# Decoding NF4 weights in a two-layer attention and FFN kernel: seven squared factors in halves, or six ScalarE curves and six whole-tile VectorE terms

## The chip, the cores and the metric

The kernel runs on one core of one Trainium2 chip, as one launch. The metric is the device time of the whole program in microseconds (us), the median of the runs. PE is TensorE, ACT ScalarE, DVE VectorE, POOL GpSimd and SP SyncE, whose queue issues the DMAs.

## The reference

Four stages, each added to `x` (2 x 256 tokens x 512): a quantised product with the context, a feed-forward layer whose weights are NF4 codes, a grouped-query attention over context and latents, and a mixture of experts. The change concerns the second, and the attention's keys and values of the context are made beside it.

```
NF4_CODE = jnp.array([-1.0, -0.6961928009986877, ..., 0.7229568362236023, 1.0])      # 16 levels
def dequant_nf4(q, absmax, shape):
    w = NF4_CODE[q.reshape(-1)]
    w = w.reshape(-1, BLOCK) * absmax[:, None]          # BLOCK = 64
    return w.reshape(shape)
HD, M = (512, 1792)
g = jnp.einsum('bsh,mh->bsm', x, Wg)                    # Wg, Wu: M x HD; Wd: HD x M
u = jnp.einsum('bsh,mh->bsm', x, Wu)
h = jax.nn.silu(g) * u
return jnp.einsum('bsm,hm->bsh', h, Wd)
...
k = (kv @ Wk); v = (kv @ Wv)                            # kv: context, then latents
k = rms_norm(k, k_norm_w)
```

## The kernel before

The program is written by hand in engine order: each engine has its own list of instructions, executed in that order, and semaphores are all that joins them. There is no planner. An instruction that waits holds up everything behind it on its engine.

The 1792 hidden columns are cut into 14 **units** of 128. A unit's weights (gate, up and down, 3 x 512 columns) stand in one tile `w0[b]` of 128x1536 f32, in two buffers, `b = u % 2`. The codes come by DMA as int32 (`code_buf[b]`), the block scales as 128x1536 f32 (`absmax_buf[b]`).

**Decode.** The 16 levels are written as a product: `(code - 7) * absmax` times seven factors `(square + c)`. ScalarE's `squares` (L438) makes one square of the whole tile, 128x1536, into one of two `square_buf`; VectorE's `apply_factor` multiplies it in, by two instructions of 128x768 for each factor (L1054), after two that form the scaled code (L1045). So a unit costs 7 ScalarE and 16 VectorE instructions. Square f+2 waits until factor f is applied, as the buffers alternate. On VectorE the two halves of a factor don't depend on each other.

**Use.** On TensorE, `gate_up(u)` (L710: eight f32 products, which the trace shows as 16 instructions) waits for the whole unit; ScalarE's `activate_gate(u)` (L443) applies the silu to the gate; VectorE's `activate(u)` (L1119) forms `h0[b]`; `down(u)` (L717, four products, 8 in the trace) waits for it.

**Pairs.** `pair(i)` handles units 2i and 2i+1, and beside them one block of 128 context rows: values, keys, the keys' RMS norm, their transposition, and high and low f16 parts. Pair 0 and 1 are written out, 2 to 6 are a hardware loop. TensorE's order in a pair is: `gate_up(2i)`, half of the values of block i+1, `down(2i)`, the other half, `gate_up(2i+1)`, `transpose_keys(i)` (L733), `down(2i+1)`, `project_keys(i+1)`. The transposition waits for `norm_keys` (L464), for `values_hi` (ScalarE, L412) and for `values_lo` (VectorE, L1124), since it uses their PSUM banks. `project_keys` waits for `keys_hi` (ScalarE, L470) and `keys_lo` (VectorE, L1139). ScalarE and VectorE decode, in pair i, units 2i and 2i+1 of *their* count, which run ahead: ScalarE's first half makes unit 2i while it serves the silu of unit 2i-1, the second half makes unit 2i+1 while it serves the silu of unit 2i.

```
if n > 0:                                   # ScalarE, pair(i), first half
    squares(i, 0, range(0, 2))
    norm_keys(i - 1)
    values_hi(i, ctx_values(0, i), (KV0, KV1))
    squares(i, 0, range(2, 4))
    activate_gate(2 * i - 1)
    squares(i, 0, range(4, 5))
    keys_hi(i - 1, ctx_keys(0, i - 1), (KV0, KV1))
    squares(i, 0, range(5, NF))
```

The places of the other work between the decode's steps are thus set by the ranges in this list and by the `if f == ...` lines in VectorE's `pair`. The code before pair 0 (the **lead-in**) holds the quantised product, the splitting of the projection weights, and the decode of unit 0.

Of the kernel before, what the change touches and what calls it, by code (L numbers as in the profile page):

```python
# [17 lines left out]
P = 128  # L18
# [5 lines left out]
UNITS = FF // P  # L24
# [14 lines left out]
NF4_LEAD = 0.003969766543852396  # L39
NF4_FACTORS = [  # L40
    (-0.035814158618450165, 0.01144565548747778), (-3.722414255142212, 0.013174708932638168),
    (-0.4697154760360718, 0.1573619842529297), (-3.2984719276428223, 0.1701432317495346),
    (-1.0957497358322144, 0.33853575587272644), (-2.6926143169403076, 0.37515297532081604),
    (-1.9447404146194458, 0.3761288523674011)]
NF = len(NF4_FACTORS)
UNIT = 3 * D
HALF = UNIT // 2
# [27 lines left out]
def bass_xattn_ffn_two_layers(nc, x, ctx, ctx_t, quant, codes, absmax, wk, wv, wq, wo, norms,  # L75
# [6 lines left out]
    with ctxs:  # L82
# [46 lines left out]
        absmax_buf = [place(172, (UNIT,)), place(178, (UNIT,))]  # L129
        square_buf = [place(184, (UNIT,)), place(190, (UNIT,))]  # L130
# [27 lines left out]
        factor_b = small("factor_b", [P, NF])  # L158
# [58 lines left out]
        absmax_loaded = [sem("absmax_loaded0"), sem("absmax_loaded1")]  # L217
# [12 lines left out]
        codes_scaled, squares_ready, factors_applied = map(sem, ("codes_scaled", "squares_ready", "factors_applied"))  # L230
# [68 lines left out]
        def _(sp):  # L299
            def load_unit(i, b):  # L300
                u = 2 * i + b

                wait_past(sp, squares_ready, NF * (u - 1))
                row = bass.ds(u, 1)
                sp.dma_start(code_buf[b], codes[row, :, :].rearrange("a p n -> p (a n)")).then_inc(codes_loaded[b], 16)
                for half in range(2):
                    sp.dma_start(absmax_buf[b][half * (P // 2):(half + 1) * (P // 2), :],
                                 absmax[row, half, :].to_broadcast((P // 2, UNIT))).then_inc(absmax_loaded[b], 16)
# [7 lines left out]
            load_unit(0, 0)  # L316
# [7 lines left out]
            load_unit(0, 1)  # L324
            with sp.Fori(1, ITER) as i:
                for b in range(2):
                    load_unit(i, b)
# [37 lines left out]
            sp.wait_ge(factors_applied, 2 * NF * UNITS)  # L365
# [21 lines left out]
        def _(pool):  # L387
# [6 lines left out]
            for f, (b, _) in enumerate(NF4_FACTORS):  # L394
                pool.memset(factor_b[:, f:f + 1], b).then_inc(consts_ready, 1)
# [14 lines left out]
        def _(act):  # L410
# [19 lines left out]
            def squares(i, b, factors):  # L430

                u = 2 * i + b
                for f in factors:
                    if f == 0:
# [1056 lines left out]
```

## Time and profile before

| | |
|---|---|
| Median of 3 runs (lowest, highest) | 1064.22 us (1055.17, 1066.59) |
| The profiled execution | 1055.5 us, span 1053.1 us |
| Lead-in, up to the first `gate_up` | 0 to 73.95 us |
| Seven pairs | 73.95 to 323.24 us |
| Then | attention, from about 390 us, and experts |
| TensorE's granted clock, mean | 0.969 of full |

The span is the time from the first to the last instruction in the profile; the 2.4 us between it and the execution's time lie around it. Shares of busy time over the whole span mix stages with different limits, so the pairs are read by themselves.

### The profile page before, as it was taken

To read this page: it belongs to the slowest core of one execution; us is meant where nothing else is said; L and a number is where in the kernel's file an instruction comes from. 1 tells how busy PE (TensorE), PEld (TensorE's weight loads), DVE (VectorE), ACT (ScalarE), POOL (GpSimd) and SP (SyncE) were. 2 spreads that over 40 slices of the span, in tenths; PEclk is the share of its full clock that TensorE was granted. 3 is DMA by queue.
4 is the path that set the end of the run, shared out by engine and by line. 5 is a ranking of instruction groups with operands and counts; after the bars stand their busy time and mean duration, and the time that the engine had idled before them with its cause. 6 is when DMAs were issued, how large, how long until landed. Compare 5 with 4: busy or idle time off the path is not lost.

```text
span 1053.1 us, 14607 instructions
## 1 busy us (share of the span) xinstructions
PE 924.0 (88%) x4247; PEld 449.0 (43%) x4248; DVE 831.1 (79%) x1497; ACT 644.4 (61%) x910; POOL 216.8 (21%) x146
## 2 busy tenths in 40 slices
PE   1269998998897997899999999999999886899998
PEld 1134443443343454445454544545454433344443
DVE  6999999999986455587878788787878866777676
ACT  5458777777863556776667676767766842433331
POOL 0000000000000002544444444444444630000000
PEclk9679999999998998999999999999999998999999
DMA  7622423223210102977677766677568880223211
GB/s 261 219 60 60 120 60 105 74 73 106 60 33 7 61 1 31 192 130 157 138 153 155 148 126 157 130 163 145 120 114 160 189 221 8 91 91 114 95 30 40
DMA packets 221586, 115.83 MB, mean 110 GB/s; under 512 B 203632, under 2 KB 203632, under 8 KB 221552
## 3 DMA queue, kind: packets, MB, share of 16 engines
q1 hardware_dynamic: 221552, 115.41, 45.9%
q8 instruction: 17, 0.28, 0.1%
q14 instruction: 17, 0.14, 0.0%
HBM read 64.01 MB, written 1.05 MB: 62 GB/s over the span
## 4 chain that ended last, share of the span: by engine, by line
issue 62%; POOL 18%; PE 15%; DVE 3%; ACT 1%; DMA 0%; POOLq 0%; SPq 0%; DVEq 0%; ACTq 0%
POOL arena L406 18%; PE psum L662 15%; ACT arena L412 1%; DMA arena<-wo 0%; DVE arena L1368 0%; POOLq L405 0%; DVE arena L1289 0%; DVE bn L1020 0%; DVE arena L1374 0%; SPq L344 0%; DVE arena L1294 0%; DVE arena L1412 0%; DVE arena L1032 0%; DVE arena L1378 0%; ACT arena L644 0%
## 5 line engine op out<-in xcount | busy, mean ns | idle before, releaser
L662 PE MATMUL psum<-arena 128*128 128x512 f16 x2640 | 606.5, 383 | 65.8 <-DVE arena L1112 19.4
L662 PEld LDWEIGHTS psum<-arena 128*128 128x128 f16 (+1 forms) x2640 | 255.0, 98 | 388.9 <-issue 87.4
L406 POOL TENSOR_TENSOR arena<-arena 128x768 f16<-128x768 f32 x128 | 215.3, 1682 | 640.7 <-ACT arena L412 640.7
L412 ACT ACTIVATE arena<-arena 128x768 f16<-128x768 f32 (+2 forms) x212 | 193.0, 925 | 91.9 <-DVE arena L1374 68.8
L609 ACT ACTIVATE arena<-psum,neg_max,rq_now 128x768 f32<-128x768 f32 x128 | 126.7, 990 | 116.7 <-DVE neg_max L1271 114.2
L438 ACT ACTIVATE arena<-arena,factor_b 128x1536 f32<-128x1536 int32 x98 | 153.9, 1572 | 71.2 <-DVE arena L1054 69.4
L1054 DVE SCALAR_TENSOR_TENSOR arena<-arena 128x768 f32<-128x768 f32 x196 | 175.8, 952 | 1.7 <-ACT arena L438 1.2
L1262 DVE TENSOR_REDUCE row_max<-psum 128x1 f32<-128x768 f32 x128 | 122.1, 954 | 67.5 <-PE psum L865 67.3
L864 PE MATMUL psum<-arena 128*128 (+1 forms) x384 | 133.4, 383 | 2.7 <-ACT arena L609 2.6
L710 PE MATMUL psum<-arena 128*128 128x512 f32 x224 | 102.0, 609 | 11.6 <-DVE arena L1172 8.2
L412 ACT ACTIVATE arena<-psum 128x512 f32 (+3 forms) x126 | 71.5, 584 | 66.1 <-PE psum L662 45.3
L865 PE MATMUL psum<-arena 128*128 (+1 forms) x384 | 105.4, 275 | 0.0
L1289 DVE SCALAR_TENSOR_TENSOR arena<-psum,inv_sum,arena 128x512 f32<-128x512 f32 x128 | 95.4, 746 | 10.2 <-PE psum L662 7.9
L710 PEld LDWEIGHTS psum<-arena 128*128 128x128 f32 x224 | 43.1, 195 | 64.4 <-issue 57.0
L717 PE MATMUL psum<-arena 128*128 128x512 f32 x112 | 54.8, 635 | 12.6 <-DVE arena L1119 12.6
L1294 DVE SCALAR_TENSOR_TENSOR arena<-arena 128x1536 f16<-128x1536 f32 x20 | 35.6, 1780 | 37.2 <-ACT arena L412 37.2
L864 PEld LDWEIGHTS psum<-arena 128*128 (+1 forms) x384 | 40.3, 105 | 47.0 <-ACT arena L609 4.9
L1368 DVE SCALAR_TENSOR_TENSOR arena<-psum,combine,arena 128x512 f32<-128x512 f32 x80 | 54.3, 743 | 0.0
L865 PEld LDWEIGHTS psum<-arena 128*128 (+1 forms) x384 | 37.7, 98 | 14.4 <-issue 0.3
L717 PEld LDWEIGHTS psum<-arena 128*128 128x128 f32 x112 | 21.5, 200 | 38.1 <-issue 22.1
L808 PEld LDWEIGHTS psum<-ones,arena 128*128 128x128 f32 x256 | 34.4, 196 | 4.7
L1216 DVE SCALAR_TENSOR_TENSOR arena<-arena 128x1024 f16<-128x1024 f32 x16 | 20.1, 1256 | 14.6 <-ACT arena L412 14.6
(118 smaller groups left out, 600.5 us busy)
## 6 DMA issues: line engine op xcount, KB each, us to landing
arena<-experts SPq DMA_DIRECT2D x20, 768.0 KB, 4.4
arena<-codes SPq DMA_DIRECT2D x14, 768.0 KB, 5.0
arena<-absmax SPq DMA_DIRECT2D x28, 384.0 KB, 6.9
arena<-wq SPq DMA_DIRECT2D x8, 1024.0 KB, 6.1
arena<-wo SPq DMA_DIRECT2D x16, 512.0 KB, 4.7
arena<-ctx SPq DMA_DIRECT2D x2, 1024.0 KB, 11.6
arena<-ctx_t SPq DMA_DIRECT2D x1, 2048.0 KB, 17.5
arena<-wv SPq DMA_DIRECT2D x1, 2048.0 KB, 21.9
```

The costliest lines, as they stand in the source:

```text
L406: pool.tensor_tensor(lo, probs[n % 2], hi, ALU.subtract).then_inc(probs_split, 1)
L412: nc.scalar.activation(o, i, ACT.Copy, scale=scale).then_inc(done, 1)
L438: nc.scalar.activation(square_buf[(NF * b + f) % 2], code_buf[b], ACT.Square, scale=0.25, bias=factor_b[:, f:f + 1]).then_inc(squares_read ...
L609: nc.scalar.activation(probs[n % 2], SCORE[n % 2], ACT.Exp, scale=rq_now[:, h * TT + s:h * TT + s + 1], bias=neg_max[:, n % 4:n % 4 + 1], ...
L662: m = nc.tensor.matmul(o, lhs(a, k), rhs(b, k), start=first and n == 0, stop=last and n == total - 1)
L710: m = nc.tensor.matmul(o, w0[b][:, c + k * P:c + (k + 1) * P], xnT32[:, k, :], start=k == 0, stop=k == KD - 1)
L717: m = nc.tensor.matmul(DOWN[t], h0[b][:, t * P:(t + 1) * P], w0[b][:, 2 * D:3 * D], start=first, stop=True, skip_group_check=True)
L864: nc.tensor.matmul(o[:, 0:CTX], q, key_head(KTc[kb], g, b * CTX, CTX), start=p == 0, stop=p == parts - 1)
L865: m = nc.tensor.matmul(o[:, CTX:KEYS], q, key_head(KTl[kb], g, b * (KEYS - CTX), KEYS - CTX), start=p == 0, stop=p == parts - 1)
L1054: vec.scalar_tensor_tensor(w0[b][:, r], square_buf[(NF * b + f) % 2][:, r], NF4_FACTORS[f][1], w0[b][:, r], ALU.add, ALU.mult)\
L1262: m = step.did(vec.tensor_reduce(row_max[:, c], SCORE[n % 2], AX, ALU.max))
L1289: vec.scalar_tensor_tensor(x_res[:, s, :], PROJ[h % 2], inv_sum[:, c:c + 1], x_res[:, s, :], ALU.mult, ALU.add)\
```

## The change

The levels are now written as a sum and product of six curves, which ScalarE makes of the code, or of another curve: `a` and `b` (squares of a line in the code), `bend` (an absolute value of a line in the code), `aa` (a square made of `a`), `b1` and `b0` (squares made of `b`). VectorE's `combine_term` joins them by six instructions, each over the whole 128x1536:

| d | what it does | waits for |
|---|---|---|
| 0 | bend_buf = max(bend, floor) + a | curve `bend` |
| 1 | bend_buf = max(aa, floor) + bend_buf | curve `aa`, term 0 |
| 2 | w0[b] = (b1 + c) * w0[b] (holding b0) | curve `b0` |
| 3 | w0[b] = (bend_buf + c) * w0[b] | term 2 |
| 4 | w0[b] = max(b1, floor) + w0[b] | term 3 |
| 5 | w0[b] = (w0[b] + c) * absmax | term 4, the scales |

Curve `b` is written into `w0[b]` itself, `b0` over it. So ScalarE, at `b`, now waits for `down` of two units earlier; before, VectorE waited for it at its first instruction of the unit. The curve buffers stand once, not twice. `absmax_buf` stands once as well, and its load is issued when the unit before is decoded, in SP's queue ahead of the next codes.

The six curves take the places of the seven squares in `pair`, and the six terms those of the seven factors:

```diff
@@ ScalarE @@
+                order = FIRST_ORDER if isinstance(u, int) and u == 0 else CURVE_ORDER
+                last_reader = {"a": 1, "aa": 2, "bend": 4, "b1": 5}
...
+                    if name in last_reader and (not isinstance(u, int) or u > 0):
+                        act.wait_ge(terms_combined, TERMS * (u - 1) + last_reader[name])
+                    if name == "b":
+
+                        wait_past(act, down_done, u - 1)
...
-                    squares(i, 0, range(0, 2))
+                    curves(i, 0, range(0, 2))
                     norm_keys(i - 1)
                     values_hi(i, ctx_values(0, i), (KV0, KV1))
-                    squares(i, 0, range(2, 4))
+                    curves(i, 0, range(2, 4))
                     activate_gate(2 * i - 1)
-                    squares(i, 0, range(4, 5))
+                    curves(i, 0, range(4, 5))
                     keys_hi(i - 1, ctx_keys(0, i - 1), (KV0, KV1))
-                    squares(i, 0, range(5, NF))
-                squares(i, 1, range(0, 3))
+                    curves(i, 0, range(5, NC))
+                curves(i, 1, range(0, 3))
                 if n > 0:
                     copy_keys(i)
-                squares(i, 1, range(3, 4))
+                curves(i, 1, range(3, 4))
                 activate_gate(2 * i)
-                squares(i, 1, range(4, NF))
...
@@ VectorE @@
-                    for f in range(NF):
-                        apply_factor(i, 0, f)
-                        if f == 0:
+                    for d in range(TERMS):
+                        combine_term(i, 0, d)
+                        if d == 0:
                             values_lo(i, ctx_values(0, i), ctx_values(1, i), (KV0, KV1))
-                        if f == 2:
+                        if d == 3:
                             activate(2 * i - 1, 1)
-                        if f == 4:
+                        if d == 4:
                             keys_lo(i - 1, ctx_keys(0, i - 1), ctx_keys(1, i - 1), (KV0, KV1))
...
-                    apply_factor(i, 1, f)
-                    if f == 3:
+                    combine_term(i, 1, d)
+                    if d == 3:
                         activate(2 * i, 0)
...
@@ the waiting side, with CURVE_ORDER = ("a", "b", "aa", "bend", "b1", "b0") @@
+                if curve is not None:
+                    dve.wait_ge(curves_ready, NC * u + order.index(curve) + 1)
...
@@ SP @@
                 for b in range(2):
-                    load_unit(i, b)
+                    load_absmax(2 * i + b - 1)
+                    load_codes(i, b)
+            load_absmax(UNITS - 1)
```

In the lead-in unit 0 has its own order (`FIRST_ORDER`: a, bend, aa, b, b1, b0): `a` and `bend` stand ahead of the copies of the quantised x, where one square stood, and `b0` stands behind `values_hi(0)`.

ScalarE, second half of the loop's pair, before. L438 is a square, L412 copies the projected keys, L458 squares them, L443 is the silu of unit 2i:

```order
L438 ACTIVATE arena<-arena,factor_b 128x1536 [waits factors_applied]
L412 ACTIVATE arena<-psum 128x512 [waits k_transposed,k_projected] x2
L458 ACTIVATE arena<-arena 128x1024 [waits k_copied]
L72 ISA
L438 ACTIVATE arena<-arena,factor_b 128x1536 [waits factors_applied]
L443 ACTIVATE arena<-psum 128x512 [waits gate_done]
L72 ISA
L438 ACTIVATE arena<-arena,factor_b 128x1536 [waits factors_applied]
```

And of the change. L462 is a curve, here `b`, `aa`, then `bend`; L467 is the silu; the last row is `b1` and `b0`:

```order
L462 ACTIVATE arena<-arena,curve_b 128x1536 [waits down_done]
L458 ISA [waits terms_combined]
L462 ACTIVATE arena<-arena,curve_b 128x1536 [waits curves_ready]
L422 ACTIVATE arena<-psum 128x512 [waits k_transposed,k_projected] x2
L482 ACTIVATE arena<-arena 128x1024 [waits k_copied]
L453 REGISTER_ALU
L462 ACTIVATE arena<-arena,curve_b 128x1536 [waits terms_combined]
L467 ACTIVATE arena<-psum 128x512 [waits gate_done]
L453 REGISTER_ALU
L460 REGISTER_ALU [waits terms_combined]
L462 ACTIVATE arena<-arena,curve_b 128x1536 [waits curves_ready] x2
```

The two curves that terms 2 to 5 read stand behind the silu, which waits for `gate_done`.

VectorE at the same place, before: L1054 is half a factor (factor 3 here), L1119 is `activate`, the other rows belong to the keys' norm:

```order
L994 TENSOR_SCALAR k_t<-k_v 128x8 [waits dve_step]
L1054 SCALAR_TENSOR_TENSOR arena<-arena 128x768 [waits factors_applied,squares_ready]
L1054 SCALAR_TENSOR_TENSOR arena<-arena 128x768 [waits factors_applied]
L1119 SCALAR_TENSOR_TENSOR arena<-psum,arena 128x512 [waits up_done,gate_activated]
L997 TENSOR_SCALAR k_r<-k_t 128x8 [waits dve_step]
```

And of the change: L1074 is a term, first 2 and later 3, L1146 the reduction of the keys' squares, L1137 is `activate`:

```order
L1074 SCALAR_TENSOR_TENSOR arena<-arena 128x1536 [waits curves_ready]
L1145 REGISTER_ALU
L1146 TENSOR_REDUCE k_ss<-arena 128x8 [waits k_squared]
L66 ISA
L1149 TENSOR_SCALAR k_v<-k_ss 128x8 [waits dve_step]
L66 REGISTER_ALU
L1015 TENSOR_SCALAR k_t<-k_v 128x8 [waits dve_step]
L1074 SCALAR_TENSOR_TENSOR arena<-arena 128x1536 [waits terms_combined]
L1137 SCALAR_TENSOR_TENSOR arena<-psum,arena 128x512 [waits up_done,gate_activated]
```

`activate` stays in its place behind the decode step numbered 3, but the step numbered 2 ahead of it now waits for the last curve of the unit.

## Rows read from the trace of the kernel before

**Rows 1.** Page, part 1: engine, busy us (share of the span), instructions

```profile
PE 924.0 (88%) x4247; PEld 449.0 (43%) x4248; DVE 831.1 (79%) x1497; ACT 644.4 (61%) x910; POOL 216.8 (21%) x146
```

**Rows 2.** Page, part 5: groups by line; busy us, mean ns of one

```profile
L438 ACT ACTIVATE arena<-arena,factor_b 128x1536 f32<-128x1536 int32 x98 | 153.9, 1572 | 71.2 <-DVE arena L1054 69.4
L1054 DVE SCALAR_TENSOR_TENSOR arena<-arena 128x768 f32<-128x768 f32 x196 | 175.8, 952 | 1.7 <-ACT arena L438 1.2
...
L1294 DVE SCALAR_TENSOR_TENSOR arena<-arena 128x1536 f16<-128x1536 f32 x20 | 35.6, 1780 | 37.2 <-ACT arena L412 37.2
```

**Rows 3.** Windows, pair 0 and 5: length; busy us PE, PEld, DVE, ACT, POOL; PEclk, DMA, GB/s

```profile
73.90:110.30 36.40, 35.15 (x104) 15.75 (x105) 34.02 (x44) 26.99 (x28) 0.00 (x0) 0.92 0.29 80
258.10:295.20 37.10, 32.68 (x106) 14.47 (x105) 35.05 (x52) 28.95 (x31) 0.00 (x0) 1.00 0.20 54
```

**Rows 4.** Timeline of TensorE, one pass: start, duration, [idle before it <-releaser]

```profile
258.19 7.03 PE L710 MATMUL psum<-arena 128*128 128x512 f32 x16
265.06 2.75 PE L662 MATMUL psum<-arena 128*128 128x512 f16 x12
267.66 3.70 PE L717 MATMUL psum<-arena 128*128 128x512 f32 x8
271.19 2.75 PE L662 MATMUL psum<-arena 128*128 128x512 f16 x12
274.66 7.13 PE L710 MATMUL psum<-arena 128*128 128x512 f32 x16 [0.71 <-DVE arena L1054]
281.63 1.04 PE L733 MATMUL psum<-ident,arena 128*128 128x128 f32 x8
285.19 3.70 PE L717 MATMUL psum<-arena 128*128 128x512 f32 x8 [2.52 <-DVE arena L1119]
290.07 5.34 PE L662 MATMUL psum<-arena 128*128 128x512 f16 x24 [1.18 <-DVE arena L1139]
295.25 7.03 PE L710 MATMUL psum<-arena 128*128 128x512 f32 x16
```

**Rows 5.** Timeline of ScalarE and VectorE in the same pass

```profile
263.52 1.22 DVE L1128 TENSOR_REDUCE k_ss<-arena 128x8 f32<-128x1024 f32 x1
...
264.86 0.58 ACT L443 ACTIVATE arena<-psum 128x512 f32<-128x512 f32 x1
...
265.33 3.28 ACT L438 ACTIVATE arena<-arena,factor_b 128x1536 f32<-128x1536 int32 x2
266.92 0.68 DVE L1119 SCALAR_TENSOR_TENSOR arena<-psum,arena 128x512 f32<-128x512 f32 x1
...
276.12 2.43 ACT L464 ACTIVATE arena<-arena,k_r 128x128 f32<-128x128 f32 x8
...
278.46 1.05 ACT L412 ACTIVATE arena<-psum 128x512 f32 x2
...
279.30 1.29 DVE L1124 SCALAR_TENSOR_TENSOR arena<-psum,arena 128x512 f32 x2 [1.14 <-ACT arena L412]
...
285.78 1.25 ACT L470 ACTIVATE arena<-psum,w_qk 128x512 f32 x2
```

**Rows 6.** Timeline of the lead-in and the first gate_up

```profile
22.11 2.02 ACT L412 ACTIVATE arena<-psum 128x512 bf16<-128x512 bf16 x4
...
60.70 1.06 ACT L412 ACTIVATE arena<-psum 128x512 f16<-128x512 f32 x2
...
67.27 1.83 DVE L1054 SCALAR_TENSOR_TENSOR arena<-arena 128x768 f32<-128x768 f32 x2 [1.20 <-ACT arena L438]
...
72.57 1.28 DVE L1172 COPY arena<-psum 128x512 f32<-128x512 f32 x2
...
73.95 9.97 PE L710 MATMUL psum<-arena 128*128 128x512 f32 x16 [8.16 <-DVE arena L1172]
```

**Rows 7.** Timeline of TensorE after a wait

```profile
136.96 5.40 PE L717 MATMUL psum<-arena 128*128 128x512 f32 x8 [2.54 <-DVE arena L1119]
```

**Rows 8.** Windows: the same place; PEclk is the granted clock

```profile
137.80:141.80 4.00, 4.00 (x7) 1.54 (x5) 4.00 (x6) 3.85 (x4) 0.00 (x0) 0.58 0.00 0
```

More of the change, by code:

```diff
@@ L128, in bass_xattn_ffn_two_layers @@
         code_buf = [place(160, (UNIT,), i32), place(166, (UNIT,), i32)]
[L129 to L130 removed]
+        absmax_buf = place(172, (UNIT,))
+        a_buf, bend_buf, aa_buf, b1_buf = place(178, (UNIT,)), place(184, (UNIT,)), place(190, (UNIT,)), place(198, (UNIT,))
         gate_act = place(196, (TOK,))
@@ L157, in bass_xattn_ffn_two_layers @@
         ones = small("ones", [P, 1])
-        factor_b = small("factor_b", [P, NF])
+        curve_b = small("curve_b", [P, NC])
         quant_in = small("quant_in", [P, 4])
@@ L393, in _ @@
             pool.memset(combine[:, :, 0:SHARED], INV).then_inc(consts_ready, 1)
-            for f, (b, _) in enumerate(NF4_FACTORS):
-                pool.memset(factor_b[:, f:f + 1], b).then_inc(consts_ready, 1)
+            for f, (_, b) in enumerate(CURVES.values()):
+                pool.memset(curve_b[:, f:f + 1], b).then_inc(consts_ready, 1)
             step.wait()
@@ L428, in _, with curves @@
             ctx_to_quants(1)
[L430 removed]
+            def curves(i, b, which):
                 u = 2 * i + b
[L433 to L439 removed]
+                order = FIRST_ORDER if isinstance(u, int) and u == 0 else CURVE_ORDER
+                source = {"a": code_buf[b], "b": code_buf[b], "bend": code_buf[b], "aa": a_buf, "b1": w0[b], "b0": w0[b]}
+                target = {"a": a_buf, "b": w0[b], "bend": bend_buf, "aa": aa_buf, "b1": b1_buf, "b0": w0[b]}
+                last_reader = {"a": 1, "aa": 2, "bend": 4, "b1": 5}
+                for j in which:
+                    name = order[j]
+                    if name == "a":
+                        act.wait_ge(codes_loaded[b], 16 * (i + 1))
+                    if name in last_reader and (not isinstance(u, int) or u > 0):
+                        act.wait_ge(terms_combined, TERMS * (u - 1) + last_reader[name])
+                    if name == "b":
+                        wait_past(act, down_done, u - 1)
+                    if name == "aa":
+                        act.wait_ge(curves_ready, NC * u + order.index("a") + 1)
+                    if name in ("b1", "b0"):
+                        act.wait_ge(curves_ready, NC * u + order.index("b") + 1)
+                    f = CURVE_ORDER.index(name)
+                    nc.scalar.activation(target[name], source[name], ACT.Abs if name == "bend" else ACT.Square, scale=CURVES[name][0],
+                                         bias=curve_b[:, f:f + 1]).then_inc(curves_ready, 1)
             def activate_gate(u):
@@ L495, in _ @@
                 copy(x_qT[:, k, :], bank[4 + k][:, 0:TOK // 2].bitcast(bf16), 1.0, x_qT_ready)
-            squares(0, 0, range(1, 2))
             act.wait_ge(ctxT_loaded, 16)
@@ L500, in _ @@
                 copy(ctxT[0][:, k, :], ctxT32[:, k, :], 1.0, ctxT_hi)
-            squares(0, 0, range(2, 3))
+            curves(0, 0, range(2, 3))
             act.wait_ge(wv_loaded, 16)
@@ L507, in _ @@
                 copy(w_k[0][:, k, :], wk32[:, k, :], WSCALE, wk_hi)
-            squares(0, 0, range(3, 5))
+            curves(0, 0, range(3, 5))
             values_hi(0, ctx_values(0, 0), (KV0, KV1))
-            squares(0, 0, range(5, 6))
+            curves(0, 0, range(5, NC))
             copy_keys(0, banks=(GATE, UP))
-            squares(0, 0, range(6, NF))
             for k in range(0, KD, 2):
@@ L1161, in pair @@
                 run(norm)
-            for f in range(1, 4):
-                apply_factor(0, 0, f)
+            for d in range(1, 4):
+                combine_term(0, 0, d)
             values_lo(0, ctx_values(0, 0), ctx_values(1, 0), (KV0, KV1))
-            for f in range(4, NF):
-                apply_factor(0, 0, f)
+            for d in range(4, TERMS):
+                combine_term(0, 0, d)
             run(key_rms(0))
```

93 lines of the change are left out of this document (46 added, 47 removed).

## The prediction

> **What bounds the kernel now.** The busy line [rows 1] comes first, and misleads: over the whole span TensorE is busy 88% and VectorE 79%, but the change lives in 249 us of seven pairs, so I cut the windows there, one for each pass of `pair` [rows 3]. Pair 5 takes 37.1 us; VectorE is busy 35.05 of them, TensorE 32.68, ScalarE 28.95. VectorE is nearly full. Then the timeline of TensorE in that pass [rows 4], since all three engines meet there. It stands still three times: 0.71 us ahead of `gate_up(2i+1)` (the decode is late), 2.52 ahead of `down(2i+1)` (`h` is late), 1.18 ahead of `project_keys` (`keys_lo` is late). All three end with VectorE. From 258.19 to 295.25 are 37.06 us, less 4.41 of waits is 32.6 us, below which a pair can't go. So 4.4 us a pair are to be had, and any wait of TensorE that the change makes longer is paid in full, as its list is fixed.
>
> **What the change takes away.** *VectorE.* 32 instructions of 768 columns leave each pair. One takes 0.952 us [rows 2], but in pairs they overlap a little: 35.05 us of busy time hold 32 of about 0.88. That is 28.2 us. In come 12 of 1536 columns. The nearest row is L1294, the same operation at that width with an f16 output: 1.78 us [rows 2]. Two halves one after the other would bound it above at 1.90, and 1.76 (twice 0.88) is about what the overlapped pairs take, so I keep 1.78: 21.4 us, 6.8 us less a pair. *ScalarE.* 14 instructions of 1.572 us become 12, 3.1 us less; their width is that of before, and `bend` as an absolute value I price as a square. The list of ScalarE shows one table load ahead of all this in both programs, so none is added. The codes' and scales' DMAs have the same bytes.
>
> **What it adds: new places to wait.** Before, factor f needed only square f, and squares ran ahead. Now term 2 needs `b0`, the last of the six curves, and terms 3 to 5 follow it. `activate`, which TensorE waits for, stands behind term 3. I walk through one pair, time 0 being the start of `gate_up(2i)` (258.19 in the trace).
>
> *First half.* TensorE finishes the gate half-way through its 7.03 us [rows 4], at 3.5. ScalarE gives the silu, 0.5 until its next start, and then `b1` and `b0`, together 3.28 us as two squares take now [rows 5]: 7.3. VectorE has done terms 0 and 1 and stands at term 2: 7.3 to 9.0. Then the reduction of the keys' squares and two small steps, 1.65 from its start at 263.52 to the factor behind it (`activate` follows at 266.92, one factor later) [rows 5]: 10.7. Term 3: 12.4. `activate`, 0.68 and 0.06 of passing on: 13.1. TensorE wants `down(2i)` at 9.4 (267.66 less 258.19 is 9.47). **Wait 3.7 us**, where there was none. What is queued behind it: `down`, the second half of the values, `gate_up(2i+1)`, which so starts at 19.3 and ends at 26.2. Terms 4 and 5 are done at about 17.9, so the old wait of 0.71 is gone.
>
> *Between.* ScalarE has made `a` of the next unit and stands at `b`, behind the new wait for `down(2i)`, which ends at 16.7; `b` to 18.2. The keys' rstd is ready at about 18.4. `norm_keys` 2.43: 20.9. `values_hi` 1.05: 21.9 [rows 5]. `aa` and `bend` 3.1: 25.0. Only now can VectorE do term 0, and `values_lo` stands behind it: 26.8, and 1.29 more [rows 5]: 28.1. The transposition waits for `values_lo` and was due at 26.2. **Wait 1.9 us**, new.
>
> *Second half.* The transposition runs 28.1 to 29.1. `keys_hi` 1.25 [rows 5], of which the first half starts a little early: 29.9. `b0` stands behind `keys_hi`: 31.5. Term 2, term 3: 35.0. `activate` and passing on: 35.8. `down(2i+1)` was due at 29.1. **Wait 6.7 us**, for 2.52 before. `keys_lo` is done 3.1 later, under the 3.7 of `down(2i+1)`, so the old 1.18 goes.
>
> Sum: 32.6 + 3.7 + 1.9 + 6.7 = 44.9 us a pair, for 37.06. The walk closes on itself: in the next pair `bend` of unit 2i+3 ends just as the next gate does, behind `project_keys` and the copies of the keys, and nothing else arrives later. The scales' load is no term. It is issued when the unit before is decoded (17.9) and read at about 39; codes and scales take far less than that now.
>
> **Lead-in.** ScalarE makes `a` and `bend` ahead of the copies that start at 22.11 [rows 6]: 1.57 us later. VectorE has 3.6 us of halves before that place and now one term, and stands waiting for TensorE; following it through the two products I get 1.3 us late at the layer norm. Then VectorE works without a gap up to unit 0's terms. Term 2 needs `b0`, which ScalarE makes behind `values_hi(0)`. That copy starts at 60.70 now [rows 6], so `b0` comes at about 62, while VectorE is through with term 1 at 58.8: 3.4 us lost, the same size as what unit 0 saves (from 14 halves, with a wait of 1.20 among them, to five terms). VectorE reaches the copy at 72.57 [rows 6] at about 74.2. Lead-in: +1.6 us.
>
> **Sum, at the clock as it is.** Pair 0 takes 36.4 us [rows 3], with 1.18 of wait in it, 35.2 without; its waits come to 2.7 (TensorE is slower at its start, so `h` is less late), 1.8 and 6.7: 46.4, +10.0. Pairs 1 to 5: 5 x 44.9 less the 184.9 us from 110.35 to 295.25: +39.6. Pair 6 has no next keys; its wait ahead of `down` is 3.7 instead of 0.71 ahead of `gate_up`: +3.0. With the lead-in +54.2. Attention and experts are not touched.
>
> **TensorE's clock.** A wait of 2.54 us was enough once for the next `down` to take 5.40 us [rows 7] instead of 3.70 [rows 4], at a granted clock of 0.58 over those 4 us, most of it at 1.2 GHz [rows 8]. After the 8.16 us of idle ahead of the first `gate_up` that took 9.97 us [rows 6] instead of 7.03. So a fall costs 1.7 to 2.9 us. Of the five waits of about 2.5 us in the pairs two were followed by one. For the six of 6.7 us, with 1.9 more just ahead, I expect one each time, at 2.6: 15.6 us. The seven of 2.7 to 3.7 us lie between; I take five falls at 1.85: 9.2. Together 24.8 us. This is on the path, as TensorE's work sets everything in the walk.
>
> The row of 5.40 us says that a short wait can be enough. The Trainium skill, TensorE: Matmul & The Clock Gate, What's actually happening, puts it as "the default state is throttled, and activity releases the throttle". By that rule each of the long waits would be answered by a fall, as I take it; without any fall the sum would be the 54.2 us above.
>
> **The number.** 1055.5 (the profiled execution) + 54.2 + 24.8 = 1134.5 us. That execution lies 8.7 us below the median of the three runs and next to the lowest, so I add half of the distance: 1139 us.
>
> **The rivals.** *Faster: VectorE's load is the limit.* VectorE is the fullest engine in the pairs [rows 3] and all three waits end with it [rows 4]. If 6.8 us less of work a pair emptied them, six pairs would fall to 32.6 us, the lead-in would gain 4.5 us less the 1.3, and the kernel would take 1055.5 - 6 x 4.4 - 0.7 - 3 = 1025 us. It decides from the point at which `b0` is ready before VectorE wants it, that is if ScalarE ran more than about 4 us ahead at the silu. Against it: ScalarE's list has `b1` and `b0` behind the silu and `b0` behind `keys_hi`, and both of those wait for TensorE. The Trainium skill, Trace Analysis, Optimizing Scalar/DVE Operations, has both sides: grouping into larger operations helps where the engine is saturated, and where engines cause bubbles on others, breaking instructions up may let work finish sooner. The first would give the 1025 us. The waits in rows 4 are bubbles on TensorE, and by the second the whole-tile terms between `b0` and `activate` (3.5 us, twice a pair) are the price. *Slower without the clock:* the waits of the walk, hardly a fall: 1055.5 + 54.2, with half of the offset 1114 us. *A fall for the long waits only:* 1055.5 + 54.2 + 15.6 + 4 = 1129 us. *The walk overrates:* `b0`'s wait is partly hidden, for instance if ScalarE's curves overlap more; the first two waits halve (-2.8 us a pair) and few clocks fall: about 1098 us. *Nothing visible:* the lighter load and the later `b0` cancel, 1064 us; that needs the 6.7 and 3.7 us both to be wrong.
>
> **How the numbers follow.** The forecast, falls after most waits, 0.45; falls after the long waits only, 0.22; none, 0.12; the walk overrates, 0.08; worse than the forecast, every fall at its highest and attention disturbed, above 1158 us, 0.05; nothing visible 0.03; faster 0.05. About 1% is what a measurement of this kernel can tell from no change. Faster by more than that 0.05, within 0.03, slower 0.92. The range leaves out the last three and part of the overrated walk: 1104 to 1158 us.
>
> **What the profile of the changed kernel would show.** Passes of `pair` 45 to 50 us long, VectorE busy about 29 us of each. TensorE idle ahead of `down(2i+1)` by 6 to 7 us and ahead of `down(2i)` by 3 to 4, both released by `activate`, and ahead of the transposition by about 2. VectorE idle ahead of terms, released by ScalarE's curves, where it had 1.2 us of that in the whole trace [rows 2]. ScalarE idle ahead of `b`, released by `down`. Granted clock in the pairs below 0.95. I am wrong if passes are near 33 us, if TensorE's longest wait in a pair is under 4 us, or if the pairs are as walked and the clock stays full.

## The result, and the profile after

| | before | changed |
|---|---|---|
| Median (lowest, highest), 4 runs each | 1059.7 us (1054.6, 1066.6) | 1126.7 us (1125.6, 1130.1) |
| Profiled execution, span | 1055.5, 1053.1 | 1130.1, 1127.7 |
| TensorE's granted clock, mean | 0.969 | 0.933 |

The ratio is 1.063, with a 95% interval of 1.055 to 1.071: the change makes the kernel 6.3% slower. The time was forecast at 1139 us, within 1104 to 1158.

The busy line and the two groups of the decode, from the page of the changed kernel; they answer to [rows 1, 2]. L1074 is `combine_term`, L462 is `curves`; the last numbers are the engine's idle time ahead of the group, and what ended it.

```profile
PE 947.5 (84%) x4248; PEld 458.6 (41%) x4248; DVE 779.1 (69%) x1357; ACT 621.2 (55%) x896; POOL 216.4 (19%) x145
...
L1074 DVE SCALAR_TENSOR_TENSOR arena<-arena 128x1536 f32<-128x1536 f32 x84 | 147.4, 1755 | 129.8 <-ACT arena L462 128.7
...
L462 ACT ACTIVATE arena<-arena,curve_b 128x1536 f32<-128x1536 f32 (+1 forms) x84 | 128.1, 1567 | 104.8 <-PE psum L738 104.8
```

The change does what it says. VectorE has 52 us less to do and ScalarE 23. But VectorE now stands idle for 129.8 us ahead of its terms, where it had 1.7 us ahead of its factors [rows 2], and ScalarE 104.8 us ahead of its curves. Now the timeline of TensorE in one pass of `pair`, as in [rows 4]:

```profile
216.81 7.03 PE L731 MATMUL psum<-arena 128*128 128x512 f32 x16
223.68 2.75 PE L683 MATMUL psum<-arena 128*128 128x512 f16 x12
229.62 5.40 PE L738 MATMUL psum<-arena 128*128 128x512 f32 x8 [3.19 <-DVE arena L1137]
234.85 2.75 PE L683 MATMUL psum<-arena 128*128 128x512 f16 x12
237.44 7.03 PE L731 MATMUL psum<-arena 128*128 128x512 f32 x16
246.09 1.09 PE L754 MATMUL psum<-ident,arena 128*128 128x128 f32 x8 [1.61 <-DVE arena L1142]
253.85 5.66 PE L738 MATMUL psum<-arena 128*128 128x512 f32 x8 [6.67 <-DVE arena L1137]
259.35 5.34 PE L683 MATMUL psum<-arena 128*128 128x512 f16 x24
264.53 4.03 PE L731 MATMUL psum<-arena 128*128 128x512 f32 x9
```

A pass takes 47.7 us (216.81 to 264.53) for 37.06. The three waits of before are gone or grown: nothing ahead of `gate_up(2i+1)` (L731 at 237.44) and of `project_keys` (L683 at 259.35), 3.19 us ahead of `down(2i)`, 1.61 ahead of the transposition (L754), 6.67 ahead of `down(2i+1)`. These three repeat to a hundredth or two in every pass from 1 to 5.

ScalarE and VectorE in the same pass, as in [rows 5]. L467 is the silu, L1137 `activate`, L1142 `values_lo`:

```profile
220.20 3.55 DVE L1074 SCALAR_TENSOR_TENSOR arena<-arena 128x1536 f32<-128x1536 f32 x2 [9.39 <-ACT arena L462]
...
220.45 0.60 ACT L467 ACTIVATE arena<-psum 128x512 f32<-128x512 f32 x1 [0.28 <-PE psum L731]
...
220.94 4.50 ACT L462 ACTIVATE arena<-arena,curve_b 128x1536 f32<-128x1536 f32 x3
...
227.21 1.75 DVE L1074 SCALAR_TENSOR_TENSOR arena<-arena 128x1536 f32<-128x1536 f32 x1
228.88 0.68 DVE L1137 SCALAR_TENSOR_TENSOR arena<-psum,arena 128x512 f32<-128x512 f32 x1
...
235.05 1.58 ACT L462 ACTIVATE arena<-arena,curve_b 128x1536 f32<-128x1536 int32 x1 [9.62 <-PE psum L738]
...
239.83 3.03 ACT L462 ACTIVATE arena<-arena,curve_b 128x1536 f32<-128x1536 f32 x2
...
242.89 1.76 DVE L1074 SCALAR_TENSOR_TENSOR arena<-arena 128x1536 f32<-128x1536 f32 x1 [8.23 <-ACT arena L462]
...
244.57 1.28 DVE L1142 SCALAR_TENSOR_TENSOR arena<-psum,arena 128x512 f32 x2
...
248.04 3.03 ACT L462 ACTIVATE arena<-arena,curve_b 128x1536 f32<-128x1536 f32 x2
249.65 3.55 DVE L1074 SCALAR_TENSOR_TENSOR arena<-arena 128x1536 f32<-128x1536 f32 x2 [2.13 <-ACT arena L462]
253.12 0.68 DVE L1137 SCALAR_TENSOR_TENSOR arena<-psum,arena 128x512 f32<-128x512 f32 x1
```

Read from the end backwards. `down(2i+1)` at 253.85 waits for `activate` at 253.12, that for terms 2 and 3 (249.65), those for `b0`, the first of the two curves at 248.04, and that stood behind `keys_hi`, which ScalarE could make only when the transposition (246.09) had run. VectorE was idle for 2.13 us ahead of term 2. Further up, `b` at 235.05 waited 9.62 us for `down(2i)`, and so `bend` comes late, term 0 (242.89) after 8.23 us of idle time, and `values_lo` behind it. In the first half the three curves from 220.94, behind the silu at 220.45, are `b1`, `b0` and the next unit's `a`; term 3 starts at 227.21, `activate` at 228.88, `down(2i)` at 229.62.

The windows tell of the clock. Columns as in [rows 3]; PEclk is the third from the right:

```profile
75.10:121.60 46.50, 36.64 (x104) 16.17 (x105) 24.69 (x20) 22.45 (x26) 0.00 (x0) 0.87 0.25 71
216.81:264.53 47.72, 36.25 (x106) 15.86 (x104) 27.23 (x31) 25.58 (x29) 0.00 (x0) 0.86 0.24 65
229.60:235.00 5.40, 5.38 (x9) 2.21 (x10) 4.79 (x12) 0.00 (x0) 0.00 (x0) 0.68 0.00 0
253.80:259.40 5.60, 5.55 (x9) 2.38 (x10) 4.65 (x4) 0.00 (x0) 0.00 (x0) 0.64 0.00 0
```

Pass 3 has a granted clock of 0.86, and the two stretches under `down` 0.68 and 0.64: part of each at 1.2 GHz. TensorE stood still before both.

The lead-in, for [rows 6]:

```profile
23.80 2.01 ACT L422 ACTIVATE arena<-psum 128x512 bf16<-128x512 bf16 x4
...
28.29 0.75 DVE L1110 TENSOR_SCALAR arena<-psum,qp 128x512 f32<-128x512 f32 x1 [1.44 <-PE psum L717]
...
62.00 3.55 DVE L1074 SCALAR_TENSOR_TENSOR arena<-arena 128x1536 f32<-128x1536 f32 x2 [3.24 <-ACT arena L462]
...
75.13 9.69 PE L731 MATMUL psum<-arena 128*128 128x512 f32 x16 [8.33 <-DVE arena L1190]
```

The copies of the quantised x (L422 at 23.80) start 1.7 us later, VectorE waits 1.44 us for the product behind them at 28.29, and 3.24 us for `b0` at 62.00. The first `gate_up` starts 1.2 us later than before.

### The profile page after: what moved, and what is told of

Its sections match the earlier page's. It is cut to its first block, busy times and chain, and to the rows that moved or that the text cites. A ratio compares the mean times of both kernels' runs of the same rounds, so it can differ in the third digit from the quotient of the medians.

```text
span 1127.7 us, 14252 instructions
## 1 busy us (share of the span) xinstructions
PE 947.5 (84%) x4248; PEld 458.6 (41%) x4248; DVE 779.1 (69%) x1357; ACT 621.2 (55%) x896; POOL 216.4 (19%) x145
## 4 chain that ended last, share of the span: by engine, by line
issue 64%; POOL 17%; PE 14%; DVE 3%; ACT 1%; DMA 0%; POOLq 0%; SPq 0%; DVEq 0%; ACTq 0%
POOL arena L416 17%; PE psum L683 14%; ACT arena L422 1%; DMA arena<-wo 0%; DVE arena L1386 0%; POOLq L415 0%; DVE bn L1041 0%; DVE arena L1307 0%; SPq L354 0%; DVE arena L1392 0%; DVE arena L1312 0%; DVE arena L1430 0%; DVE arena L1053 0%; DVE arena L1396 0%; ACT arena L665 0%
## 5 line engine op out<-in xcount | busy, mean ns | idle before, releaser
L683 PE MATMUL psum<-arena 128*128 128x512 f16 x2640 | 610.8, 385 | 60.8 <-DVE arena L1130 19.7
L683 PEld LDWEIGHTS psum<-arena 128*128 128x128 f16 (+1 forms) x2640 | 256.9, 99 | 384.8 <-issue 84.3
L422 ACT ACTIVATE arena<-arena 128x768 f16<-128x768 f32 (+2 forms) x212 | 193.0, 925 | 81.0 <-DVE arena L1392 58.9
L1074 DVE SCALAR_TENSOR_TENSOR arena<-arena 128x1536 f32<-128x1536 f32 x84 | 147.4, 1755 | 129.8 <-ACT arena L462 128.7
L462 ACT ACTIVATE arena<-arena,curve_b 128x1536 f32<-128x1536 f32 (+1 forms) x84 | 128.1, 1567 | 104.8 <-PE psum L738 104.8
L738 PE MATMUL psum<-arena 128*128 128x512 f32 x112 | 73.0, 813 | 60.8 <-DVE arena L1137 60.8
L422 ACT ACTIVATE arena<-psum 128x512 f32 (+3 forms) x126 | 72.3, 585 | 92.5 <-PE psum L683 71.7
L731 PE MATMUL psum<-arena 128*128 128x512 f32 x224 | 101.1, 605 | 8.3 <-DVE arena L1190 8.3
L738 PEld LDWEIGHTS psum<-arena 128*128 128x128 f32 x112 | 28.1, 263 | 99.3 <-DVE arena L1137 65.9
L731 PEld LDWEIGHTS psum<-arena 128*128 128x128 f32 x224 | 43.4, 194 | 58.9 <-issue 57.1
L654 ACT ACTIVATE arena<-psum 128x512 f32<-128x512 f32 x20 | 11.9, 596 | 44.9 <-PE psum L683 44.9
```

The costliest lines, as they stand in the source:

```text
L422: nc.scalar.activation(o, i, ACT.Copy, scale=scale).then_inc(done, 1)
L462: nc.scalar.activation(target[name], source[name], ACT.Abs if name == "bend" else ACT.Square, scale=CURVES[name][0], bias=curve_b[:, f:f + ...
L683: m = nc.tensor.matmul(o, lhs(a, k), rhs(b, k), start=first and n == 0, stop=last and n == total - 1)
L731: m = nc.tensor.matmul(o, w0[b][:, c + k * P:c + (k + 1) * P], xnT32[:, k, :], start=k == 0, stop=k == KD - 1)
L738: m = nc.tensor.matmul(DOWN[t], h0[b][:, t * P:(t + 1) * P], w0[b][:, 2 * D:3 * D], start=first, stop=True, skip_group_check=True)
L1074: vec.scalar_tensor_tensor(o, in0, scalar, in1, op0, op1).then_inc(terms_combined, 1)
```

## The experiments

Two theories were set against each other first. **A, the places:** TensorE waits because `b1`, `b0` and `bend` stand behind work that itself waits for TensorE, and `activate` and `values_lo` stand behind the terms that need them. **B, the width:** a whole-tile instruction holds up what stands behind it. Each group of runs has its own runs of the kernel before, so ratios are given beside the times.

**Halves.** Back to two VectorE instructions for each term; the counts that other engines wait for are doubled, and `activate` stays behind both halves of term 3:

```diff
-                vec.scalar_tensor_tensor(o, in0, scalar, in1, op0, op1).then_inc(terms_combined, 1)
+                for c in range(2):
+                    r = slice(c * HALF, (c + 1) * HALF)
+                    if d in (1, 3, 4, 5):
+                        dve.wait_ge(terms_combined, 2 * (TERMS * u + d - 1) + c + 1)
+                    vec.scalar_tensor_tensor(o[:, r], in0[:, r], scalar, in1[:, r], op0, op1).then_inc(terms_combined, 1)
```

> Each of the six terms is made by two VectorE instructions of 128x768, as the factors were, the halves independent of each other; all else is the changed kernel. Theory A (the places of the curves): TensorE waits because curve b0 stands behind the silu and behind keys_hi; the halves change nothing in that, 168 instructions at about 0.88 us each take what 84 at 1.757 take, so the time stays at 1127 us within 4 us, a pass of pair at 47.7 us. Theory B (the width: a whole-tile instruction holds up activate and values_lo behind it): two halves let the dependent chains overlap, passes shrink by 1.5 us or more, and the kernel comes to 1117 us or less.

Measured: 1127.6 us, ratio 1.066 (1.063 to 1.070), an interval that overlaps the changed kernel's. TensorE's waits, from its timeline:

```profile
230.73 5.40 PE L738 MATMUL psum<-arena 128*128 128x512 f32 x8 [3.38 <-DVE arena L1139]
...
247.27 1.09 PE L754 MATMUL psum<-ident,arena 128*128 128x128 f32 x8 [1.68 <-DVE arena L1144]
255.05 5.43 PE L738 MATMUL psum<-arena 128*128 128x512 f32 x8 [6.69 <-DVE arena L1139]
```

3.38, 1.68 and 6.69 us, those of whole tiles or slightly more, and a pass takes 47.8 us, where B asked for 1.5 us less. B's forecast fails, and the overlap of halves gives nothing in these places: the group of terms is busy 151.6 us as halves and 147.4 as wholes. This run leaves `activate` behind both halves; that a whole tile in front of it need not hold it up is shown by the reordered kernel below.

**b0 ahead of the keys.** ScalarE alone, one place:

```diff
-                    curves(i, 0, range(4, 5))
+                    curves(i, 0, range(4, NC))
                     keys_hi(i - 1, ctx_keys(0, i - 1), (KV0, KV1))
-                    curves(i, 0, range(5, NC))
```

> One line of ScalarE's list moves: in the first half of a pair, curve b0 stands ahead of keys_hi instead of behind it. Theory A: b0 comes about 2.6 us earlier there, of which TensorE's wait ahead of down(2i+1) gives back what is not taken by terms in front: 6.67 us becomes about 4.8, the other two waits (3.19 and 1.62) stay. Six pairs give 11 us: 1116 us. If the falls of the clock after that wait went too, 8 us more. Theory B: no change of more than 2 us, since the widths are the same.

Measured: 1110.0 us, ratio 1.050 (1.047 to 1.053).

```profile
222.47 3.70 PE L737 MATMUL psum<-arena 128*128 128x512 f32 x8 [3.18 <-DVE arena L1136]
...
237.24 1.09 PE L753 MATMUL psum<-ident,arena 128*128 128x128 f32 x8 [1.62 <-DVE arena L1141]
242.78 6.23 PE L737 MATMUL psum<-arena 128*128 128x512 f32 x8 [4.45 <-DVE arena L1136]
```

The kernel gained more than the 11 us expected. The wait went from 6.67 to 4.45 us, by 2.2 instead of 1.9, and the other two stayed. A pass takes 44.36 us. That is 3.36 us less than in the changed kernel, of which the last 1.1 came from the clock, in a way that wasn't expected: `down(2i)` takes 3.70 us again although its wait is the same 3.18, and `down(2i+1)` 6.23 instead of 5.66.

**activate early.** VectorE alone:

```diff
-                        if d == 3:
+                        if d == 1:
                             activate(2 * i - 1, 1)
...
-                    if d == 3:
+                    if d == 1:
                         activate(2 * i, 0)
```

> Only VectorE's list changes: activate stands behind term 1 instead of behind term 3, in both halves of the pair. It then needs none of b1 and b0. Theory A: the waits ahead of down(2i) (3.19 us) and down(2i+1) (6.67 us) fall to 0 and under 2 us, but the terms behind them come no earlier, so others appear: about 2 us ahead of gate_up(2i+1), 3.4 ahead of the transposition, 4 ahead of project_keys (keys_lo still stands behind term 4). A pass takes 44 to 46 us instead of 47.7, the kernel 1106 to 1118 us. If all of the loss lay in the place of activate alone, the passes would fall to about 35 us and the kernel to 1050.

Measured: 1102.7 us, ratio 1.046 (1.040 to 1.051).

```profile
226.14 7.13 PE L731 MATMUL psum<-arena 128*128 128x512 f32 x16 [1.52 <-DVE arena L1074]
236.36 1.97 PE L754 MATMUL psum<-ident,arena 128*128 128x128 f32 x8 [3.08 <-DVE arena L1142]
...
247.44 8.25 PE L683 MATMUL psum<-arena 128*128 128x512 f16 x24 [4.69 <-DVE arena L1157]
```

Both waits for `h` are gone but for under 1.2 us, and three others stand in their place: 1.52 us ahead of `gate_up(2i+1)`, 3.08 ahead of the transposition, 4.69 ahead of `project_keys`. The pass of these rows, 46.6 us, is the longest: the passes 1 to 5 take 42.9 to 46.6, on average 44.3, as the last wait varies from 1.67 to 4.69 us and with it the clock behind it. The pass is within what was expected, the kernel 3 us below it. So it isn't one place: each list has several steps in the way, and freeing one shows the next.

**Reordered.** All of them. Each half of a pair gets an order of curves of its own; nothing else is changed in what is computed, in widths or in buffers:

```diff
+PAIR_ORDERS = (("a", "aa", "bend", "b", "b1", "b0"), ("b", "a", "bend", "aa", "b1", "b0"))
...
-                    curves(i, 0, range(0, 2))
-                    norm_keys(i - 1)
+                    curves(i, 0, range(0, 5))
                     values_hi(i, ctx_values(0, i), (KV0, KV1))
-                    curves(i, 0, range(2, 4))
+                    norm_keys(i - 1)
+                    curves(i, 0, range(5, NC))
                     activate_gate(2 * i - 1)
-                    curves(i, 0, range(4, 5))
                     keys_hi(i - 1, ctx_keys(0, i - 1), (KV0, KV1))
-                    curves(i, 0, range(5, NC))
...
-                curves(i, 1, range(3, 4))
+                curves(i, 1, range(3, NC))
                 activate_gate(2 * i)
-                curves(i, 1, range(4, NC))
...
-                        if d == 3:
+                        if d == 2:
                             activate(2 * i - 1, 1)
-                        if d == 4:
                             keys_lo(i - 1, ctx_keys(0, i - 1), ctx_keys(1, i - 1), (KV0, KV1))
...
-                    if d == 3:
+                    if d == 2:
                         activate(2 * i, 0)
-                    if d > 1:
-                        for _ in range(3):
-                            next(norm, None)
+                    for _ in range((6, 0, 0, 3, 3, 0)[d]):
+                        next(norm, None)
```

> The same curves, terms, widths and buffers, in other places. ScalarE, first half: a, aa, bend, b, b1, values_hi, norm_keys, b0, silu, keys_hi; second half: b, a, bend, copies of the keys, aa, b1, b0, silu. VectorE: activate and keys_lo behind term 2; the first six steps of the keys' norm behind term 0. Theory A: every wait of TensorE in the pairs goes, passes are 32.5 to 33.5 us, the clock stays full, and the kernel takes about 1036 us, 2% less than before the change. Theory B: whole-tile terms still hold up h and values_lo, passes stay above 36 us and the kernel above 1055.

Measured: 1037.6 us, ratio 0.983 (0.979 to 0.986): faster than the kernel before. TensorE's timeline, with no wait in it that the view marks, and the window of the pass:

```profile
216.38 3.60 PE L742 MATMUL psum<-arena 128*128 128x512 f32 x8
...
229.27 1.04 PE L758 MATMUL psum<-ident,arena 128*128 128x128 f32 x8
230.41 3.70 PE L742 MATMUL psum<-arena 128*128 128x512 f32 x8
233.95 5.34 PE L687 MATMUL psum<-arena 128*128 128x512 f16 x24
```

```profile
206.93:239.13 32.20, 32.10 (x105) 14.68 (x104) 27.49 (x32) 25.80 (x30) 0.00 (x0) 1.00 0.35 98
```

32.20 us, of which TensorE is busy 32.10, at the full clock. Whole-tile terms stand ahead of `activate` here too, and B's passes above 36 us don't come. This shows A: all 6.3% were a matter of places, and with them in order the six curves are faster than the old decode in its old places. Whether the old decode would gain as much from an order of its own wasn't tried beyond the one move below.

**Fill.** The clock's share, by products that nobody reads, in TensorE's waits:

```diff
+            def fill(u, count):
+                pe.wait_ge(gate_activated, u + 1)
+                for _ in range(count):
+                    nc.tensor.matmul(GATE, w_k[0][:, 0, 0:P], w_v[0][:, 0, 0:512], start=True, stop=True)
+
             def down(u, b):
+                fill(u, 24 if b else 12)
                 pe.wait_ge(h_ready, u + 1)
```

> The changed kernel, with products that nobody reads in the place of TensorE's waits: ahead of each down it waits for the silu and then makes 12 (unit 2i) or 24 (unit 2i+1) f16 products of 512 columns into the gate's PSUM bank, which the next gate_up overwrites. Laid end to end they take about 2.6 and 5.2 us at the upper clock, less than the waits of 3.19 and 6.67 us they fill. The output is not changed. If the longer down (5.40 and 5.45 to 5.70 us for 3.70) is the granted clock that falls in a wait, each comes back to about 3.7, the clock of the pairs rises to near 1.0, and 13 x 1.8 us go: about 1104 us. If it is something else in a waiting down, nothing goes, and the time stays at 1127 us.

Measured: 1108.1 us, ratio 1.052 (1.048 to 1.057).

```profile
217.90 2.75 PE L737 MATMUL psum<-arena 128*128 128x512 f16 x12
221.25 3.70 PE L744 MATMUL psum<-arena 128*128 128x512 f32 x8 [0.60 <-DVE arena L1143]
...
236.95 5.34 PE L737 MATMUL psum<-arena 128*128 128x512 f16 x24
243.79 3.70 PE L744 MATMUL psum<-arena 128*128 128x512 f32 x8 [1.50 <-DVE arena L1143]
```

```profile
208.44:252.51 44.07, 40.36 (x142) 18.01 (x141) 27.23 (x31) 25.58 (x29) 0.00 (x0) 1.00 0.25 71
```

L737 is the filling. Each `down` takes 3.70 us again, the clock of the pass is 1.00, and the pass 44.07 us instead of 47.72. The waits themselves are as long as before, filled or not: `down(2i)` starts 12.8 us after `gate_up(2i)` in both. So the falls of the clock were 3.65 us of each pass. By the medians the filled kernel is 19 us shorter (1126.7 less 1108.1), but that counts the filling's own cost too: ahead of the last `down`, where TensorE didn't wait in the changed kernel, the 24 products stand in its way for about 5 us. In the traces the seven pairs take 301.2 us for 317.0, 15.8 less; with the 5 added the clock's share is about 21 us, an estimate from these rows.

**The kernel before, activate early.** Is VectorE's load what TensorE waited for there?

```diff
-                        if f == 2:
+                        if f == 1:
                             activate(2 * i - 1, 1)
-                        if f == 4:
+                        if f == 3:
                             keys_lo(i - 1, ctx_keys(0, i - 1), ctx_keys(1, i - 1), (KV0, KV1))
```

> The kernel before, with seven factors in halves. In the first half of a pair VectorE's activate stands behind factor 1 instead of 2, and keys_lo behind factor 3 instead of 4. VectorE's work is the same. If the 2.52 and 1.18 us of waits were a matter of place, they go and a pass falls towards 33 us, the kernel to about 1035 us. If they are VectorE's load (35 us busy of each 37.1), the waits move to gate_up and a pass can't go under 35.5: 1047 to 1055 us.

Measured: 1074.5 us, ratio 1.017 (1.014 to 1.019). Neither expectation holds: it got slower. Below are ScalarE and VectorE ahead of `down(2i+1)`, and a wait that is new, ahead of `down(2i)` in the next pass:

```profile
215.68 1.57 ACT L438 ACTIVATE arena<-arena,factor_b 128x1536 f32<-128x1536 int32 x1 [1.37 <-DVE arena L1054]
217.16 0.58 ACT L443 ACTIVATE arena<-psum 128x512 f32<-128x512 f32 x1
217.77 0.69 DVE L1119 SCALAR_TENSOR_TENSOR arena<-psum,arena 128x512 f32<-128x512 f32 x1 [2.12 <-ACT arena L443]
...
218.51 5.40 PE L717 MATMUL psum<-arena 128*128 128x512 f32 x8 [2.52 <-DVE arena L1119]
...
240.67 3.70 PE L717 MATMUL psum<-arena 128*128 128x512 f32 x8 [1.53 <-DVE arena L1119]
```

And the same two steps in the kernel before, in the pass of [rows 4]:

```profile
283.83 0.58 ACT L443 ACTIVATE arena<-psum 128x512 f32<-128x512 f32 x1
...
284.44 0.69 DVE L1119 SCALAR_TENSOR_TENSOR arena<-psum,arena 128x512 f32<-128x512 f32 x1 [0.39 <-ACT arena L443]
```

The silu (L443) starts at 217.16 as it stands behind a square (215.68) which waits for VectorE's factor 1. That is 9.17 us after `gate_up(2i+1)` (207.99), and in the kernel before it is 9.17 us too (283.83 less 274.66). Moving `activate` ahead makes nothing earlier: VectorE stands idle for 2.12 us at 217.77 for the silu, where it had 0.39, `down` still waits 2.52, and the factors behind are later. With the new 1.53 us ahead of `down(2i)` a pass takes 39.7 us. So that 2.52 us of the kernel before [rows 4] was already an order's wait in a ring between the two engines, and not simply load.

**Reordered, with load.** Two more whole-tile instructions, whose result nobody reads, in each unit from unit 1 on (with one wait of VectorE ahead of pair 0 for the tile that they read):

```diff
+                if d in (1, 4) and not (isinstance(u, int) and u == 0):
+                    wait_past(dve, extra_done, 2 * (u - 1) + d // 4)
+                    vec.scalar_tensor_tensor(extra, flat(xnT32)[:, 0:UNIT], 1.0, flat(xnT32)[:, 0:UNIT], ALU.add, ALU.mult)\
+                        .then_inc(extra_done, 1)
```

> The reordered kernel, with two more whole-tile VectorE instructions in each unit from unit 1 on, behind terms 1 and 4, which read a tile that stays and write one that nobody reads. VectorE's load of a pair goes from 27.2 to about 34.3 us, near that of the kernel before. If the gain of the reordered kernel over the one before is what VectorE has less to do, passes go from 32.2 to 34.5 to 36 us and the kernel to about 1052 to 1058 us, like the kernel before. If it is the order alone, passes stay at 32.2 to 33 us.

Measured: 1048.6 us, ratio 0.993 (0.990 to 0.996).

```profile
250.11:285.06 34.95, 32.63 (x105) 14.50 (x104) 33.83 (x36) 25.95 (x30) 0.00 (x0) 1.00 0.32 90
```

```profile
232.85 7.13 PE L736 MATMUL psum<-arena 128*128 128x512 f32 x16 [1.46 <-DVE arena L1079]
```

The pass is within what was expected, 34.95 us with VectorE busy 33.83 of them, the kernel a little under it. The old kind of wait is back, 1.46 us ahead of `gate_up(2i+1)`. By the ratios (0.983, 0.993, 1.000) the reordered kernel beats the one before by some 18 us, 11 of them go when VectorE's load is put back, and 7 stay. By the traces the seven pairs take 249.3 us before, 223.0 reordered and 239.0 with the load: 16 of 26 us go. So the lighter decode is worth 11 to 16 us, once the places let it count. It may be a little more, as the load put back is not quite the old one: VectorE is busy 33.83 us of a pass, and was 35.05 [rows 3].

**Reordered, lead-in too.** In the lead-in `bend` behind the copies, `b0` ahead of `values_hi(0)`, term 0 behind the splits:

```diff
-            curves(0, 0, range(0, 2))
+            curves(0, 0, range(0, 1))
...
+            curves(0, 0, range(1, 2))
...
-            curves(0, 0, range(3, 5))
+            curves(0, 0, range(3, NC))
             values_hi(0, ctx_values(0, 0), (KV0, KV1))
-            curves(0, 0, range(5, NC))
...
-            combine_term(0, 0, 0)
...
-            for d in range(1, 4):
+            for d in range(0, 4):
```

> The reordered kernel, and in the lead-in curve bend behind the copies of the quantised x, b0 ahead of values_hi(0), and term 0 of unit 0 behind the splits of the projection weights, with terms 1 to 3. The 1.3 us that the quantised product lost and the 3.24 us for which VectorE waited for b0 go, term 0 costs 1.76 in its new place: the first gate_up starts at about 71 to 72 us instead of 75.3, and the kernel gains 3 to 4 us on the reordered one.

Measured: 1031.3 us, ratio 0.976 (0.974 to 0.979), the fastest version. The first `gate_up` starts at 72.33 us for 75.29 in the reordered one, 3.0 us earlier, where 71 to 72 had been expected; the kernel gained 6.3 by the medians for an expected 3 to 4. That is more than the lead-in shows, the pairs take 222.4 us for 223.0, and the two were run in different groups, so the rest isn't put down to the edit.

## Why the prediction was right, and where it missed

**The mechanism held.** The walk through a pass gave waits of 3.7, 1.9 and 6.7 us; the trace shows 3.19, 1.61 and 6.67, at the three places named, with the releasers named. The old 0.71 and 1.18 us went as said. The experiments on `b0`, on `activate` and on all the places move the very steps that the walk was made of, and the waits follow.

**The number was too high by 12 us,** 1139 for 1126.7. In the lead-in and the pairs the trace shows +68.9 us for 79.0 forecast; the next three points take these 10.1 us apart. The offset of 4.5 us was too much as well. Against that stand 5.7 us behind the pairs, which nobody forecast, less 3.4 us from the profiled execution to the median. So a part of the misses met and cancelled.

**The walk was long by 0.8 us a pass,** 4.2 in passes 1 to 5. Without the falls of the clock a pass takes 44.07 us (the filled kernel) and not 44.9. The waits are all of it, 11.5 us for 12.3, and of these 0.5 lies in the first: two squares were priced at 3.28 [rows 5], while the changed kernel makes three curves (220.94) in 4.50, two in about 3.0; a term is 1.757 us, not 1.78; and `down(2i)` was due at 9.6 us and not at 9.4. The second wait is 0.3 us shorter than walked.

**The clock was counted too dear, and split wrongly.** I priced the six long waits at 2.6 us each and the short ones at five falls of 1.85, 24.8 us in all. In the trace every one of the six short waits of 3.19 us is followed by a fall (`down` 5.40 us, +1.7), and the long ones cost 1.5 to 2.0 us (5.18 to 5.70), not 2.6: 10.2 and 11.1 us, 21.3 together, 3.5 less than forecast. The filled kernel agrees, with about 21. That the sum is so near is partly luck, as one error made up for the other. The long ones cost less than the idle time ahead of the first `gate_up` had suggested, the short ones fell more often than counted. The Trainium skill, TensorE: Matmul & The Clock Gate, What's actually happening, says that activity releases the throttle. The filled kernel agrees: its pass has a granted clock of 1.00 for 0.86. As taken for the prediction, each long wait was answered by a fall, six of six.

**Lead-in:** +1.2 us for +1.6. **Pair 0:** 46.5 us for 46.4, but 1.5 of them are a fall of the clock that the 46.4 didn't hold, so its waits were priced 1.4 us too high. **Pair 6:** 4.1 us longer, 1.7 of it a fall of the clock, so 2.4 for the 3.0 forecast.

**Behind the pairs** the profiled execution is 5.7 us longer still, where nothing was expected to change. It needn't come from the change: from the end of the seventh pair to the end of the span the ten traces of this case take 728.7 to 740.4 us, in no order that follows their edits. The reordered kernel takes 735.5 and the same with load 729.7, the kernel before 729.9 and that with `activate` moved 737.2. The longest has a granted clock of 0.96 there, the shortest 0.98. What makes it vary isn't shown.

**The last 4.5 us,** half of the distance from the profiled execution to the median of three runs, were wrong. Of the later runs of the kernel before 11 of 13 on one chip lie between 1053.9 and 1057.9 us; two of the first three were high, and the profiled one was the usual one.

**The advice on width didn't decide.** The Trainium skill, Perfetto Trace Analysis, Optimizing Scalar/DVE Operations, says that breaking up instructions may let work finish sooner where ScalarE or VectorE aren't saturated but cause bubbles on other engines. I had put the whole-tile terms ahead of `activate` down as the price. Broken in two they leave the waits at 3.38, 1.68 and 6.69 us: in this chain, with `activate` behind both halves, two halves take as long as the whole.

**The faster rival** had the price of the pairs right and its condition stated: it needed `b0` to be ready before VectorE wants it. The reordered kernel nearly meets that condition (in its trace `b0` keeps VectorE waiting for 0.38 and 1.11 us of a pass), and its pairs are 26.3 us shorter than before, for the rival's 27.1. It comes to 1037.6 us and not 1025, as its lead-in is 1.3 us longer where the rival had 3 us less, and the stage behind the pairs was long in its trace. The rival's reason was only part of the truth: 10 of the 26 us stay with the load put back, and the kernel before with `activate` moved waits for an order as well.

## What to carry to other kernels

Where every engine has a fixed list, replacing steps whose operands come one by one (factor f needs the factor before it and square f) by steps that all need the last operand made (terms 2 to 5 need `b0`) means that the lists must be ordered anew: look for what now stands between a result that another engine waits for and the operand it needs, before counting the work saved. A wait of TensorE costs its length, and often a slower stretch behind it as well (`down` at 5.40 us for 3.70). And free one wait at a time only to learn; the gain comes when the whole ring is clear: passes of 47.7 us came to 44.4 and 44.3 by single moves, and to 32.2 by all of them.

## What the runs showed of the hardware

The same wait doesn't always cost the same clock. TensorE stands still for 3.18 or 3.19 us ahead of `down(2i)` in two kernels. In the changed one `down` then takes 5.40 us in six passes of six; in the one with `b0` moved 3.70 us in six of six, and there `down(2i+1)`, after 4.45 us, takes 6.23. The length of the wait alone doesn't decide it, and no run here shows what does. With the waits filled by f16 products none of them is followed by a fall.

VectorE takes 1.757 us for 1536 columns and 0.952 for 768. By the groups' busy time a unit's six terms take 10.5 us as wholes (147.4 over 14 units) and 10.8 as halves (151.6): twelve halves at 0.952 one after the other would be 11.4, so in the group they overlap.
